# A decoder with self and cross attention: two units in one round of the loop, the cross mask on VectorE, weights fetched in parts

**Profiler page.** One profiled execution on the slowest core, in us unless ns is written; L12 is line 12 of the kernel. 1 busy time (PEld: TensorE's weight loads), 2 busy tenths in 40 slices (PEclk: granted clock), 3 DMA queues, 4 the chain that ended last, 5 costly groups with the idle time before them and its releaser, 6 DMA issues.

```text
span 2918.8 us, 56602 instructions
## 1 busy us (share of the span) xinstructions
PE 2715.7 (93%) x20986; PEld 2137.2 (73%) x20986; DVE 2220.1 (76%) x6547; ACT 1908.4 (65%) x5209; POOL 1318.0 (45%) x1485
## 2 busy tenths in 40 slices
PE   5678989999999999999999999999999999999996
PEld 3557767777777777777777777777777777777774
DVE  4677787777777778777777878777777777778764
ACT  3356666776666766766766766776766776776662
POOL 4334444554444454444454444454444454443441
PEclk7789999999999999999999999999999999999998
DMA  3000000000000000000000000000000000000000
GB/s 94 15 1 23 1 31 1 1 27 6 2 31 1 1 26 6 2 31 2 1 26 6 2 31 1 1 30 2 2 31 1 2 30 2 10 8 5 1 5 8
DMA packets 18866, 37.14 MB, mean 13 GB/s; under 512 B 2016, under 2 KB 9056, under 8 KB 18464
## 3 DMA queue, kind: packets, MB, share of 16 engines
q1 hardware_dynamic: 18592, 33.53, 3.5%
HBM read 32.47 MB, written 1.05 MB: 11 GB/s over the span
## 4 chain that ended last, share of the span: by engine, by line
PE 56%; DVE 23%; ACT 11%; POOL 7%; issue 2%; POOLq 0%; DVEq 0%
PE ps L839 7%; PE ps L858 7%; PE ps L827 7%; PE ps L732 6%; ACT work L1120 6%; DVE lnbuf L1342 5%; DVE work L1425 4%; PE ps L589 4%; PE ps L591 4%; PE ps L590 4%; PE ps L872 3%; PE ps L896 3%; PE ps L905 3%; PE ps L722 3%; POOL cwork L1566 2%; DVE cmx L1282 2%
## 5 line engine op out<-in xcount | busy, mean ns | idle before, releaser
L1625 POOL TENSOR_TENSOR work<-work,rden 128x512 f32<-128x512 f32 x768 | 783.5, 1041 | 1110.2 <-DVE rden L1431 1110.1
L1120 ACT ACTIVATE work<-work,nmx 128x256 f32<-128x256 f32 x1536 | 762.4, 497 | 651.2 <-DVE nmx L1425 651.2
L1425 DVE CUSTOM_DVE_ANT_0 work<-ps,maskb,rowscale 128x256 f32<-128x256 f32 x1536 | 646.1, 477 | 42.5 <-PE ps L827 39.4
L839 PE MATMUL ps<-ident,work 128*128 128x128 f32 x3072 | 421.3, 278 | 23.2 <-POOL work L1625 9.9
L839 PEld LDWEIGHTS ps<-ident,work 128*128 128x128 f32 x3072 | 337.5, 141 | 94.9 <-issue 43.5
L858 PE MATMUL ps<-pt,V 128*64 128x256 f32 x3072 | 375.4, 385 | 4.3 <-ACT pt L1126 3.7
L1404 DVE TENSOR_TENSOR qk_lo<-ps,qk_hi 128x512 fp32r<-128x512 f32 x384 | 250.3, 685 | 143.4 <-ACT qk_hi L1106 142.5
L1435 DVE COPY pt<-ps 128x512 f32<-128x512 f32 x384 | 259.3, 675 | 83.8 <-PE ps L839 81.3
L858 PEld LDWEIGHTS ps<-pt,V 128*64 128x64 f32 x3072 | 203.6, 136 | 114.9 <-ACT pt L1126 4.5
L1120 ACT ACTIVATION_READ_ACCUMULATOR work<-work,nmx 128x1 f32 x1536 | 286.9, 187 | 0.0
L827 PE MATMUL ps<-qk_hi 64*128 64x256 f32 x1536 | 257.3, 331 | 24.4 <-DVE C_lo L1254 11.6
(11 more groups left out here) (221 smaller groups left out, 5501.0 us busy)
## 6 DMA issues: line engine op xcount, KB each, us to landing
wo<-in_wo SPq DMA_DIRECT2D x12, 256.0 KB, 2.7
stage<-in_cqT SPq DMA_DIRECT2D x6, 512.0 KB, 3.5
stage<-in_co SPq DMA_DIRECT2D x6, 512.0 KB, 5.3
w<-in_w SPq DMA_DIRECT2D x12, 256.0 KB, 2.8
stage<-in_wq SPq DMA_DIRECT2D x5, 512.0 KB, 5.1
stage<-in_wk SPq DMA_DIRECT2D x5, 512.0 KB, 5.9
stage<-in_wv SPq DMA_DIRECT2D x5, 512.0 KB, 7.2
wo<-in_mask SPq DMA_DIRECT2D x8, 256.0 KB, 2.7
```

What stands on the lines that cost most here:

```text
L839: m = pe.transpose(ps[:, 256 * kt + 128 * a:256 * kt + 128 * a + 128], P4[:, a, h, 128 * kt:128 * kt + 128], ident[:, :])
L1120: e = act.activation(P4[:, a, h, :], P4[:, a, h, :], ACT.Exp, bias=nmx[:, x, c:c + 1], scale=-1.0, accum_out=den[:, x, c:c + 1])
L1425: k = dve.tensor_tensor_reduce(P4[:, a, h, :], ps[:, 256 * a:256 * a + 256], maskb[:, n, :], rowscale[:, n:n + 1], BIG, ALU.add, ALU.min, ...
L1625: pool.tensor_tensor(P4[:, a, :, :], P4[:, a, :, :], r, ALU.mult).then_inc(up("pool_nm", l, u, a), 1)
```

**Old kernel.**

- time, median of 3 runs: 2920.5 us (2919.01 to 2921.64)
- time of the profiled execution: 2920.62 us
- span of the profile: 2918.8 us
- busy: TensorE matmul (PE): 2715.7 us, 93%
- busy: VectorE (DVE): 2220.1 us, 76%
- busy: ScalarE (ACT): 1908.4 us, 65%
- busy: GpSimd (POOL): 1318.0 us, 45%
- L1566, POOL, cross normalisation, 128x1024: 106 times, mean 1904 ns
- L1282, DVE, maximum of a half tile, 128x512: 224 times, mean 683 ns
- longest total wait of PE: transposes L722 for POOL L1566: 30.3 us, 16 times

**Reference program.**

```python
def _mha(s, t, kv_w, q_w, o_w, o_b, mask):      # H = 16 heads of D = 64
    kv = s @ kv_w
    k, v = jnp.split(kv, 2, axis=-1)
    q = t @ q_w
    k, v, q = (_heads(k), _heads(v), _heads(q))
    scores = jnp.einsum('bhqd,bhkd->bhqk', q, k) * D ** (-0.5)
    scores = jnp.where(mask[:, None] == 0, jnp.float32(-1000000000.0), scores)
    attn = jax.nn.softmax(scores, axis=-1)
    o = jnp.einsum('bhqk,bhkd->bhqd', attn, v)
    o = o.transpose(0, 2, 1, 3).reshape(t.shape[0], t.shape[1], H * D)
    return o @ o_w + o_b
# one layer: self attention (mask 8 x 256 x 256), cross attention on the 64 context rows
# (mask 8 x 1 x 64), feed forward 128 -> 512 -> 128, each with a layer norm before it
```

**Patch.**

- One round of the loop takes units k and k+1. The scores of both stand in a row, then the value products of the pair before last, then transposes, output projection and the projection for the next pair but one. There are four background steps to a round, as before for two units. The exponential becomes a step of its own ("ex").
- `work`, which holds the probabilities, has four buffers in place of three.
- Cross attention of the six layers: the mask matmul into the scores' bank goes. VectorE adds the mask while it moves the scores to SBUF and takes the maximum from there; GpSimd subtracts the maximum in a new step "cd"; before, VectorE took the maximum from the bank and subtracted it.
- The matmuls of the folded cross weights alternate between rows 0-63 and 64-127 and write two banks at a time.
- `stage` shrinks from 3072 to 2048 columns; the cross output weights and halves of the query and key weights are fetched in separate steps.

```diff
-    for k in range(total + 4):
...
-        if k < total:
             add("sc", l, u)
-        if k >= 4 and k % 2 == 0:
+            add("sc", l, u + 1)
+        if more:
+            add("ex", l, u)
+        if k >= 4:
             add("va", *where(k - 4)[::2])
-        if 1 <= k <= total:
-            add("nm", *where(k - 1)[::2])
...
         tick()
-        if 2 <= k < total + 2:
+        if more:
+            add("nm", l, u)
+        beside_units(k)
+        if some:
             add("tu", *where(k - 2)[::2])
-        if k >= 5 and k % 2:
-            add("op", *where(k - 5)[::2])
...
+        if more:
+            add("ex", l, u + 1)
         tick()
+        if some:
+            add("tu", *where(k - 1)[::2])
+        if more:
+            add("nm", l, u + 1)
+        if k >= 4:
+            add("op", *where(k - 4)[::2])
+        tick()
+        if k + 4 < total:
+            qk(k // 2 + 2)
+        tick()
+        beside_units(k + 1)
...
-                    if l >= 0:
-                        on.wait_ge(*at("dve_m", 1))
-                        on.wait_ge(*at("pool_ones"))
-                        b = n // 2
-                        mr = maskrow[:, NCTX * b:NCTX * b + NCTX].unsqueeze(1).to_broadcast([128, 8, NCTX])
-                        m = pe.matmul(ps[:, :], ones[:, :], mr, start=False, stop=True)
...
                 for c in range(4):
                     hp = 4 * half + c
                     for twice in range(2):
-                        m = pe.matmul(ps[64 * twice:64 * twice + 64, 128 * c:128 * c + 128], lhs[p, 64 * hp:64 * hp + 64],
-                                      rhs[p, 128 * hp:128 * hp + 128], start=True, stop=True)
-                m.then_inc(up("pe_gh", l, what, par, half), 1)
+                        for par in range(2):
+                            p = slice(64 * par, 64 * par + 64)
+                            m = pe.matmul(pair[par][64 * twice:64 * twice + 64, 128 * c:128 * c + 128], lhs[p, 64 * hp:64 * hp + 64],
+                                          rhs[p, 128 * hp:128 * hp + 128], start=True, stop=True)
...
+                    if l >= 0:
+                        b = (GT * g + i) // 2
+                        on.wait_ge(*at("dve_m", 1))
+                        on.wait_ge(*at("pe_ct", Y // NT - 1, Y // GT % NG, Y % GT, 1))
+                        mr = maskrow[:, NCTX * b:NCTX * b + NCTX].unsqueeze(1).to_broadcast([128, 8, NCTX])
+                        dve.tensor_tensor(o, v, mr, ALU.add).then_inc(up("dve_cs", l, g, i, half), 1)
+                        on.wait_ge(*at("dve_cs", l, g, i, half))
+                        dve.tensor_reduce(cmx[:, x, hs], o, AX.X, ALU.max).then_inc(up("dve_cr", l, g, i, half), 1)
+                        continue
...
+            def cd(l, g, i):
+                P3, x = heads(cP_of(l, g, i)), tile(l, g, i) % 3
+                on.wait_ge(*at("dve_cr", l, g, i, 1))
+                pool.tensor_tensor(P3, P3, cmx[:, x, :].unsqueeze(2).to_broadcast([128, NH, NCTX]), ALU.subtract).then_inc(up("pool_cs", l, g, i), 1)
...
-        work = sb("work", [128, 3, 1024])
+        work = sb("work", [128, 4, 1024])
```

More of the change, by code:

```diff
@@ L238, in tiles @@
     def tiles(l, g, gap):
-        at = dict(cs=0, ce=1, cn=2, ct=gap, co=gap + 1) if gap > 4 else dict(cs=0, ce=1, cn=2, ct=4, co=5)
+        at = at = dict(cs=0, cd=0, ce=1, cn=2, ct=gap, co=gap + 1) if gap > 4 else dict(cs=0, cd=0, ce=1, cn=2, ct=4, co=5)
         hj = None
@@ L243, in tiles @@
             steps = []
-            for step in ("ct", "co", "cs", "ce", "cn"):
+            for step in ("ct", "co", "cs", "cd", "ce", "cn"):
                 i, rest = divmod(tick - at[step], gap)
                 if rest == 0 and 0 <= i < GT:
+                    if step == "cd" and l < 0:
+                        continue
                     if step == "co" and l < 0:
@@ L308, in cross_weights @@
         for what in "GH":
-            for par in range(2):
-                for half in range(2):
-                    yield [("gh", l, what, par, half)]
+            for half in range(2):
+                yield [("gh", l, what, half)]
+            if what == "G":
+                yield [("ld_out", l)]
+                yield []
+                yield []
         if l + 1 == NLAYER:
@@ L358, in schedule, with beside_units @@
         v(0, 0, n)
-    for k in range(total + 4):
+    def beside_units(k):
         slot, s = k // 16, k % 16
         l, g, u = where(k)
-        if k < total:
+        if s == 3 and slot:
+            back.start(cross(*where(k - 16)[:2], 5 if slot < NLAYER * NG else 2))
+        if k >= total:
+            return
+        if 3 <= s < 7:
+            v(slot, 1, s - 3)
+        if 11 <= s < 15 and slot + 1 < NLAYER * NG:
+            v(slot + 1, 0, s - 11)
+        if g == NG - 1 and l + 1 < NLAYER:
+            if s == 0:
+                add("ld_self", l + 1, 0)
+            if s == 10:
+                add("ld_self", l + 1, 1)
+            if s in (2, 9):
+                add("wv", l + 1, s // 9)
+            if s in (7, 13):
+                add("sw", l + 1, s // 13)
+            if s == 12:
+                add("ld_wo", l + 1, 0)
+        if g == 0:
+            if s == 4 and l:
+                add("ld_wo", l, 1)
+            if s == (12 if l == 0 else 3):
+                add("ld_cross", l)
+            if s == (13 if l == 0 else 9):
+                back.start(cross_weights(l))
+            if s == 10 and l == 0:
+                back.start(cross(-1, 3, 4))
+    for k in range(0, total + 4, 2):
+        more, some = k < total, 2 <= k < total + 2
+        l, _, u = where(k)
+        if more:
             add("sc", l, u)
-        if k >= 4 and k % 2 == 0:
+            add("sc", l, u + 1)
+        if more:
+            add("ex", l, u)
+        if k >= 4:
             add("va", *where(k - 4)[::2])
-        if 1 <= k <= total:
-            add("nm", *where(k - 1)[::2])
         if k == 0:
@@ L370, in schedule @@
         tick()
-        if 2 <= k < total + 2:
+        if more:
+            add("nm", l, u)
+        beside_units(k)
+        if some:
             add("tu", *where(k - 2)[::2])
-        if k >= 5 and k % 2:
-            add("op", *where(k - 5)[::2])
[L375 to L401, removed]
-        tick()
+        if more:
+            add("ex", l, u + 1)
+        tick()
+        if some:
+            add("tu", *where(k - 1)[::2])
+        if more:
+            add("nm", l, u + 1)
[6 more added lines that the diff above has]
+        beside_units(k + 1)
     plan.extend(back.drain())
@@ L445, in decoder_kernel @@
         w12 = sb("w12", [128, 1024])
-        stage = sb("stage", [128, 3072])
+        stage = sb("stage", [128, 2048])
         uHH = sb("uHH", [128, NG, 3 * NCTX], F32R)
@@ L462, in decoder_kernel @@
         maskrow = sb("maskrow", [128, CK], BF16)
-        ones = sb("ones", [128, 128], BF16)
         hmask = sb("hmask", [128, H0])
@@ L512, in decoder_kernel @@
         ctx_pairs = ctxT.rearrange("p (a k) -> p a k", a=NG)
-        kT0 = stage[:, 0:CK]
+        kT0 = hTf[:, 1536:1536 + CK]
         k1f, vw = w12[:, 0:512], w12[:, 512:1024].rearrange("p (a d) -> p a d", a=NG)
@@ L519, in decoder_kernel @@
         pooled, gbias = buf0[0:64, 96:96 + NB], buf0[0:64, 104:104 + NB]
-        WMq, WMo = stage[:, 512:2560], Vp[:, :, :, :].rearrange("p b h d -> p (b h d)")
+        WMq, WMo = stage[:, :], Vp[:, :, :, :].rearrange("p b h d -> p (b h d)")
         w1, w2 = w12[:, 0:512], w12[:, 512:1024]
@@ L528, in P_of @@
         def P_of(l, u):
-            return work[:, (64 * l + u) % 3, :]
+            return work[:, (64 * l + u) % 4, :]
         def T_of(l, u):
@@ L559, in raw_qk @@
         def raw_qk(l, i, half):
-            return stage[:, 1024 * i + 512 * half:1024 * i + 512 * half + 512] if l else V[:, i, 512 * half:512 * half + 512]
+            a = 1024 * (1 - half) + 512 * i
+            return stage[:, a:a + 512] if l else V[:, i, 512 * half:512 * half + 512]
         def raw_v(l, half):
-            return stage[:, 2048 + 512 * half:2560 + 512 * half] if l else V[:, 2, 512 * half:512 * half + 512]
+            return stage[:, 512 * half:512 * half + 512] if l else V[:, 2, 512 * half:512 * half + 512]
         def unit(u):
@@ L586, in tensor, with mm3 @@
             banks.begin()
-            def mm3(o, l, r, more=False):
+            def mm3(o, l, r):
                 pe.matmul(o, l[0], r[0], start=True, stop=False)
                 pe.matmul(o, l[0], r[1], start=False, stop=False)
-                return pe.matmul(o, l[1], r[0], start=False, stop=not more)
+                return pe.matmul(o, l[1], r[0], start=False, stop=True)
             def kv():
@@ L704, in cs @@
                     hs = slice(4 * half, 4 * half + 4)
-                    m = mm3(ps[:, :], (tn_hi[:, c], tn_lo[:, c]), (C_hi[:, hs, s, :], C_lo[:, hs, s, :]), l >= 0)
-                    if l >= 0:
-                        on.wait_ge(*at("dve_m", 1))
-                        on.wait_ge(*at("pool_ones"))
```

(100 more changed lines are left out.)

**Forecast.** TensorE's queue bounds the loop: 46 us (mask matmuls), 50 (edges of score visits) and 15 (folded cross weights) sum to 111 us, less 20 taken off; 2920.5 - 91 = about 2829 us, range 2780 to 2890.

**After the run.** The edit saved 4.7% of the run time.

2782.6 us (median of 4 runs, 2778.9 to 2782.9) against 2920.7 us: a ratio of 0.9525, 95% interval 0.9508 to 0.9541, or 138 us less. The profiled execution has a span of 2781.0 us.

A forecast was written before the change was run, and what follows sets the result against it.

The forecast's parts named there:

- Its base: Loop, 400 to 2800 us: TensorE busy 2327 of 2400 us, so what leaves its queue counts nearly in full.
- The term for these edges: 64-row score matmuls: half of 384 visits go at 0.35 us, 67 us, counted as 50 since some edges move.
- the fourth buffer lets the transposes run a full pair behind: Probability buffers: one more lets transposes run a full pair behind; no separate size given.
- The mask matmuls: Cross attention, six layers: 192 matmuls leave TensorE's queue at 0.24 us each, a gain of 46 us.
- 20 us deduction: GpSimd's cross subtraction, 1.9 us x 96 = 182 us, lengthens transposes' waits and last tiles; 20 us taken off overall.
- strongest way to the other side: ScalarE waits behind GpSimd's subtraction, its copies come late: 1.5 us for each of 96 tiles, about 2940 us; slower 0.06.
- The folded weights: 768 matmuls of the folded cross weights, 53 us busy, alternate between two row halves: 15 us gained.

**Why the prediction was right, and what in it was wrong.**

The prediction took 2829 us (2780 to 2890); 2782.6 us lies just inside. Its base holds: TensorE's queue bounds the loop, and what leaves it counts. That the number came so near is in part luck, for its terms do not hold singly.

**The main cause** is the new loop, in which one round takes two units. With the mask matmul kept in both loops, it took the kernel from 2906.1 to 2771.0 us, 135 us. In TensorE's timeline 71 us of them are queue time (steps from one matmul's start to the next) and 63 us are idle time. The queue time is mainly that of the row of scores: of 384 visits to the 64-row score matmuls 192 went. Where the scores of the second unit alone were moved away from those of the first, the kernel took 2861.9 us in place of 2782.6, and nearly all of the 79 us are queue time. The trace shows where: the step into the scores is 0.33 us in place of 0.23, that to their second pair 0.22 in place of 0.12, the step out 0.21, and the first matmul behind takes 0.34 in place of 0.23. The Trainium skill, "TensorEngine Tiling (Array Packing)", section "Key Properties", says that changing the tiling mode drains TensorE, while tiles of one mode can run beside each other. The trace agrees: the two 64-row matmuls of a pair, each on its own half of the rows, start 3 ns apart and the next pair 0.12 us later, and each step at a change of shape is 0.1 us longer.

**The term for these edges.** The prediction read 0.3 to 0.4 us a visit from its rows, 67 us in all, and put down 50, because "some edges move to other neighbours". Three comparisons measured it as queue time: 54 us between the loops with the mask on VectorE, 71 with the mask matmul, 75 with only the scores moved apart; that is 0.28, 0.37 and 0.39 us a visit. So the reading was right, and neighbours do matter, as its discount says; the discounted 50 lies just under the lowest of the three.

**The waits** are the part that the prediction left out. It wrote that the fourth buffer lets the transposes run a full pair behind, gave that no number, and took off 20 us in sum. In fact 63 us of idle time went with the new loop. Its round of two lets more work stand between one stage and the next: ScalarE's exponentials waited 640 us for the scores' maxima from VectorE with the old loop and 321 with the new one, and TensorE's idle time before scores fell from 27 to 4 us, before transposes from 20 to 4, before the layer norm's transposes from 19 to 11 (mask matmul in both). Which move within the round brings which of these was not tried, and neither was the new loop with three buffers.

**The mask matmuls** were put down as 46 us of gain. In the old loop they do hold 46 us of the queue, and moving the mask to VectorE gained 26.5 us. In the new loop they hold 29 us, and the move cost 11.6 us: with the matmul put back the kernel took 2771.0 us in place of 2782.6. The step that failed is that GpSimd, which "isn't full", could take the subtraction for a part of a 20 us deduction. With the subtraction alone left out the kernel took 2740.9 us, so it costs 42 us. Its 1.9 us sit between the maximum and the exponential, ScalarE's queue stands still behind it, and the copies in that queue come late for TensorE's banks. The prediction named just this as its strongest way to the other side, at 1.5 us for a tile; it is 0.43 us for a tile, and the loop covered it. (The 2940 us given for that way do not come out of its own numbers: 2920.5 - 111 + 96 x 1.5 is about 2953.)

**The folded weights** were estimated at 15 us, without a working. Their queue time fell by 24 (50.0 to 25.7). Undoing the alternation of row halves alone cost 10 us of time and 11 of queue; the other 13 us of queue go with half as many visits.

So the sum was right in sign and came near by errors that cancel. The prediction had the mask move at a gain of 46 us, where it lost 12, and its deduction of 20 took back a third of that error; it had the loop at 50 us, where it brought 135.

The open rest: that ScalarE's place behind the subtraction causes the waits before the scores is shown. They fell from 21 us to 4 or 5 both when the subtraction was left out and when the exponential stood a step later, where its own wait for GpSimd fell from 118.8 to 3.0 us. How to have that without the loss at the other end of the chain is not shown: the exponential a step later cost 167 us, since the cross transposes then waited 138 us for GpSimd's normalisation and the clock fell as well (mean 0.956 of full speed in place of 0.974). The fourth buffer was not tried by itself.

**What to carry to other kernels.**

Count the changes of TensorE's tile shape in the bounding queue and put work of one shape in a row. Read the price from all the steps around one visit, those of the neighbours too. Work taken from the bounding engine and given to one that is half idle is not free when it lands inside a chain: ask whose in-order queue stands behind the new step and which buffers that queue empties. When a change has several parts, measure them with and without each other: here the mask move gained 26.5 us beside the old loop and lost 11.6 beside the new one.

**What the hardware showed.**

- A visit to the 64-row score matmuls cost 0.28 to 0.39 us of TensorE's queue in three comparisons of 192 visits each (54, 71 and 75 us), as much as two to three steps of such a pair (0.12 us). Where only the scores were moved apart, two thirds of it were recorded at the neighbours (52 of 75 us).
- The 64x64 matmuls of the folded weights, in 24 visits in either order, take 0.048 us each from the queue with one row half after the other (36.5 us / 768) and 0.033 us with the halves alternating (25.7 / 768), 30% less rather than half.
- With the cross exponential a step later TensorE waited more and its clock was lower: 0.956 of full speed on the mean in place of 0.974. Right behind one wait of 2.78 us the step of a 512-column matmul was 0.43 us in place of 0.23, at a granted clock of 0.52.
